# The steps of two merged attentions in a new written-out order

**Profiler page.** How to read it: one execution, slowest core, us unless ns; L and a number is a source line. 1 busy time by engine, 2 the same in 40 slices (tenths; PEclk the granted TensorE clock), 3 DMA queues, 4 the chain that set the end, 5 groups by cost and what they waited for, 6 DMA issues and landing times. The chain is left out here.

```text
span 1202.6 us, 15272 instructions
## 1 busy us (share of the span) xinstructions
PE 1003.4 (83%) x5709; PEld 638.6 (53%) x5709; DVE 657.1 (55%) x1012; ACT 533.9 (44%) x978; POOL 102.6 (9%) x90
## 2 busy tenths in 40 slices
PE   4768888888888887746999998168989989999898
PEld 2434445343233322324999998135547866554586
DVE  1523555755786780154667674445547337765643
ACT  1133443225675577213887875053325331334421
POOL 2200002002000100023000000610002030000200
PEclk8688989678999898567999999589989999999899
DMA  7774814082500000037676762201100072020001
GB/s 143 153 82 66 124 54 54 10 131 50 136 2 1 1 2 1 1 122 254 204 227 215 227 225 89 70 1 73 33 1 1 1 156 55 1 106 1 1 1 36
DMA packets 73466, 93.46 MB, mean 78 GB/s; under 512 B 18697, under 2 KB 53265, under 8 KB 73137
## 3 DMA queue, kind: packets, MB, share of 16 engines
q1 hardware_dynamic: 71216, 88.29, 30.0%
q0 software_dynamic: 1536, 4.20, 1.1%
q10 hardware_dynamic: 640, 0.00, 0.0%
HBM read 65.86 MB, written 17.30 MB: 69 GB/s over the span
## 5 line engine op out<-in xcount | busy, mean ns | idle before, releaser
L1022 DVE TENSOR_REDUCE negmax<-a_bank 128x2 f32<-128x1024 f32 (+2 forms) x240 | 259.2, 1112 | 64.0 <-PE a_bank L663 24.4
L1431 ACT ACTIVATE probs<-b_bank 128x512 f32<-128x512 f32 (+1 forms) x302 | 163.9, 589 | 197.5 <-PE b_bank L718 68.6
L743 PE MATMUL o_bank<-probs,vx 128*32 128x512 f32 (+2 forms) x636 | 137.9, 651 | 3.5 <-ACT probs L1431 3.5
L663 PE MATMUL a_bank<-arena_r 48*128 48x512 f32 (+3 forms) x384 | 88.0, 484 | 51.1 <-DVE negmax L1022 21.2
L718 PE MATMUL b_bank<-arena_r 50*128 50x512 f32 (+3 forms) x384 | 95.3, 493 | 22.6 <-ACT probs L1431 15.8
L718 PEld LDWEIGHTS b_bank<-arena_r 50*128 50x128 f32 x384 | 41.7, 205 | 110.8 <-ACT probs L1431 65.8
L663 PEld LDWEIGHTS a_bank<-arena_r 48*128 48x128 f32 x384 | 40.1, 205 | 96.0 <-DVE negmax L1022 39.4
L812 PE MATMUL b_bank<-parts_r,arena_r 128*128 128x256 f32 x720 | 89.2, 283 | 2.1 <-ACT probs L1489 1.4
L824 PE MATMUL a_bank<-arena_r 128*128 128x256 f32 x720 | 89.7, 285 | 0.0
L812 PEld LDWEIGHTS b_bank<-parts_r,arena_r 128*128 128x128 f32 x720 | 87.3, 191 | 2.9 <-ACT probs L1489 1.9
L824 PEld LDWEIGHTS a_bank<-arena_r 128*128 128x128 f32 x720 | 87.2, 192 | 0.0
(11 more groups left out here) (187 smaller groups left out, 1512.8 us busy)
## 6 DMA issues: line engine op xcount, KB each, us to landing
arena<-in_L_xattn_e_w SPq DMA_DIRECT2D x30, 1024.0 KB, 5.4
arena_r<-parts_r SPq DMA_DIRECT2D x96, 128.0 KB, 5.3
arena_r<-scratch_kr SPq DMA_DIRECT2D x24, 256.0 KB, 10.1
scratch_kr<-parts_r SPq DMA_DIRECT2D x8, 512.0 KB, 3.3
sent<-in_ctx SPq DMA_DIRECT2D x15, 256.0 KB, 4.0
oT<-sent SPq DMA_DIRECT2D x15, 256.0 KB, 4.1
arena_r<-scratch_k SPq DMA_DIRECT2D x24, 128.0 KB, 8.1
arena<-in_ctx SPq DMA_DIRECT2D x2, 1024.0 KB, 12.1
```

The lines of the kernel that those rows point to most:

```text
L663: mm = pe.matmul(pair[:, e * S:e * S + n], q, k, start=True, stop=not a.causal)
L743: mm = pe.matmul(o_bank[at:at + w, q0:S], v_head(a, v_tile(a, b, kt), g * a.G + j), p, start=(kt == 0), stop=(kt == a.KT - 1), tile_positi ...
L1022: dve.tensor_reduce(negmax[:, gi % 2, half, qt, j:j + a.per_job], scores, AX.X, ALU.max, negate=True).then_inc(*a_free.next(step))
L1431: act.activation(prob_bufs[n % ring][:, 0:w], b_slot(key)[:, 0:w], ACT.Exp, scale=a.scale)\
```

**Starting point.**

| what | before |
|---|---|
| median of three runs | 1194.67 us |
| profiled execution, its own time | 1204.34 us |
| span of the profiled execution | 1202.6 us |
| TensorE busy (PE) | 1003.4 us, 83% |
| VectorE busy (DVE) | 657.1 us, 55% |
| ScalarE busy (ACT) | 533.9 us, 44% |
| mean granted clock of TensorE | 0.89 |
| row maxima on VectorE (L1022), all | 240 of 1112 ns on average |
| exponentials into probs on ScalarE (L1431) | 302 of 589 ns on average |

**Task.**

```python
# layer 0: 16 heads of 16; softmax attention with biases
x = _layernorm(x + _attn(x, x, x, sa_w.., causal=True), ln1_g, ln1_b)            # "sa0"
x = _layernorm(x + _attn(x, ctx, ctx, ca_w.., causal=False), ln2_g, ln2_b)       # "ca0"
x = _layernorm(x + _moe(x, router, experts), ln3_g, ln3_b)                       # 8 experts, 2 per token
# layer 1: 4 heads of 64
x = x + _mha(x, x, ..);  x = x + _swiglu(x, ..)                                  # "sa1"
x = x + _mha(x, ctx, ..);  x = x + _swiglu(x, ..)                                # "ca1"
```

**Patch.** The order of layer 0 is no longer paced by a rule but written out as a string of 554 letters: M (a maximum, with its "parts" or "shift"), U (two units), P ("pv", with "evict" behind the last of a group), N ("norm"), L (the steps behind an attention, in order), X (context transposes, keys and values of "ca0") and Y (projections of the second batch entry for "sa0"). Each letter takes the next step of its own stream. The value and output projections of layer 0, which were one step for 512 tokens, become four steps of 128 tokens, each with an a_bank slot of its own; the residual sum is cut likewise. The context loads are issued between the first projections. The layer 1 order stays.

```diff
+ORDER = (
+    "MMMMMMMMMMMMMMMXMUMUYMUPMUMUYXYPUMMUPPMUMYXNUXMMMXPUMUMMMXPXUMUYPPMMYYUXNUPUMMUYPMUPMXUPMUMUXMPUMMMU"
+    "MPMUMNUMPPMNUMMMPUMXUMLPMUMLULLLPMLMXPXXLNLMLUMXUMMMLUMPUMMPUMMUMUMPUPMUMPMXUMMUMPUXXUNPMUXPMUMPUMMP"
+    "UMXPUNXMPMUNUMMUPMLUMUMPLMUMMUPMUMUMPUMUMPUXMUMMPMULMLMUMPLUXUMLPMUMUPUMMUPMUUMPUMUPMXLUMMPUMUNLMUPU"
+    "LUMPUMUMPUMXUMMPUNPMUUMUMMPUXMUPUMMUMPUMUPMMUUMPUMUMPMUMUPMMUMUPUMUNPMUXUMPUMXMUMPMUMUPUMLMUPUMMUPMU"
+    "NUMPUMLPUMLULLUMPMULUMPMULMPMUMUUMPUMMUPLUMMMUPUMUPUUMMPMUMUPUMMUPUMUPULMUPUMMUPUNUMPMUUMPMUMUMPUMUP"
+    "MUUPUMMUPUMUPUNUPUUPUUNPUUPUUPUUPUUPUUPUUPUPNLLLLLLLLL"
+)
+def first_layer():
+    groups = [(n, b, g) for n in ("sa0", "ca0") for b in range(B) for g in range(ATTENTIONS[n].H // ATTENTIONS[n].G)]
...
+        jobs = [[("max", n, b, h, qt, half)] for h in range(g * a.G, (g + 1) * a.G, a.per_job)
+                for qt in range(TB) for half in range(a.nk // S)]
+        if i:
+            jobs[1].append(("shift",) + groups[i - 1])
+        jobs[-1].append(("parts", n, b, g))
+        kinds["M"] += jobs
...
+                kinds["U"].append([("unit",) + units[k], ("unit",) + units[k + 1]])
+            kinds["P"].append([("pv", n, b, g, kt, first, len(units) - first)]
+                              + ([("evict", n, b, g)] if kt == a.KT - 1 else []))
+        kinds["N"].append([("norm", n, b, g)])
...
+            kinds["L"] += [[("heads", n, b)]] + [[("proj", n, b, t)] for t in range(TB)]
+            kinds["L"] += [[("stats", n, b)], [("centre", n, b)], [("turn", n, b), ("gain", n, b)]]
+            if n == "sa0":
+                kinds["L"] += [[("split", "ca0", "q", b, c)] for c in range(DC)]
+            elif b == 0:
+                kinds["L"] += [[("route", 0)]]
+    kinds["X"] += [[("turn_ctx", u)] for u in range(B * SE // S)]
+    kinds["X"] += [[("split", "ca0", "k", u, c)] for u in range(B * SE // S) for c in range(DC)]
+    kinds["X"] += [[("v", "ca0", u, t)] for u in range(B * SE // S) for t in range(TB)]
+    kinds["Y"] += [[("split", "sa0", x, 1, 0)] for x in "kq"] + [[("v", "sa0", 1, t)] for t in range(TB)]
+    kinds["Y"] += [[("split", "sa0", x, 1, 1)] for x in "kq"]
...
+    for kind in ORDER:
+        for step in next(each[kind]):
+            steps.append(step)
...
 def schedule():
...
-        start += [("split", "sa0", "k", 0, c), ("split", "sa0", "q", 0, c)]
-    start += [("turn_x", 1), ("v", "sa0", 0)]
-    start += [("load", "ctx0"), ("load", "ctx1"), ("load", "wca0")]
...
-    parts = {"A": segment(["sa0", "ca0"], inserts, 7)}
+        start += [("split", "sa0", "k", 0, c), ("split", "sa0", "q", 0, c), ("load", "ctx%d" % c)]
+    start += [("load", "wca0"), ("turn_x", 1)] + [("v", "sa0", 0, t) for t in range(TB)]
+    parts = {"A": first_layer()}
...
-            def project_tok(key, w, src, at):
+            def project_tok(key, w, src, at, tiles=range(TB)):
 
                 pair = take_a(key)
-                for t in range(TB):
+                for i, t in enumerate(tiles):
                     for c in range(DC):
-                        mm = pe.matmul(pair[:, t * D:(t + 1) * D], src[:, c, at + t * P:at + (t + 1) * P],
+                        mm = pe.matmul(pair[:, i * D:(i + 1) * D], src[:, c, at + t * P:at + (t + 1) * P],
                                        w[:, c, :], start=(c == 0), stop=(c == DC - 1))
                 mm.then_inc(*a_full.next(key))
...
-                    x = xtok[:, b * TB:(b + 1) * TB, :]
-                    y = pair[:, :].rearrange("p (t d) -> p t d", t=TB)
+                    x = xtok[:, b * TB + step[3], :]
+                    y = pair[:, 0:D]
                 dve.tensor_tensor(x, y, x, ALU.add).then_inc(*a_free.next(step))
```

More of the change, by code:

```diff
@@ L110 @@
 LAG = 2
+SA0_UNITS = B * 4 * 12
 def segment(names, inserts, lead):
@@ L133, in segment @@
         hs = range(g * a.G, (g + 1) * a.G, a.per_job)
-        halves = range(a.nk // S if a.layer == 0 else 1)
-        jobs = [("max", n, b, h, qt, k) for h in hs for qt in range(TB) for k in halves] + [("parts", n, b, g)]
+        jobs = [("max", n, b, h, qt, 0) for h in hs for qt in range(TB)] + [("parts", n, b, g)]
         if first:
@@ L150, in segment @@
         for i in range(unit_at[gi], unit_at[gi + 1]):
-            last = max(k for k in range(i, unit_at[gi + 1]) if units[k][3] == units[i][3]) if a.layer == 0 else i
-            part = (last + 1 - unit_at[gi]) / size
+            part = (i + 1 - unit_at[gi]) / size
             want = first_at[gi + 1] + int(np.ceil(part * (first_at[gi + 2] - first_at[gi + 1]))) + lead
@@ L160, in segment @@
                 held.append((i + LAG, 0, ("pv",) + units[i][:4] + (i + 1 - block, block)))
-            if a.layer and units[i][3] > 0:
+            if units[i][3] > 0:
                 held.append((i + LAG, 1, ("sum",) + units[i]))
@@ L168, in segment @@
                     held.append((i + 11, 3, ("proj", n, b)))
[L169 to L173, removed]
             for x in sorted(x for x in held if x[0] <= i):
@@ new lines, in first_layer @@
+def first_layer():
+    groups = [(n, b, g) for n in ("sa0", "ca0") for b in range(B) for g in range(ATTENTIONS[n].H // ATTENTIONS[n].G)]
+    kinds = {kind: [] for kind in "MUPNLXY"}
+    units = []
+    for i, (n, b, g) in enumerate(groups):
+        a = ATTENTIONS[n]
+        jobs = [[("max", n, b, h, qt, half)] for h in range(g * a.G, (g + 1) * a.G, a.per_job)
[4 more added lines that the diff above has]
+        kinds["M"] += jobs
+        for kt in range(a.KT):
+            first = len(units)
+            for j in a.units_of(kt):
+                units.append((n, b, g, kt, j, len(units)))
+            for k in range(first, len(units), 2):
+                kinds["U"].append([("unit",) + units[k], ("unit",) + units[k + 1]])
+            kinds["P"].append([("pv", n, b, g, kt, first, len(units) - first)]
+                              + ([("evict", n, b, g)] if kt == a.KT - 1 else []))
+        kinds["N"].append([("norm", n, b, g)])
+    kinds["M"].append([("shift",) + groups[-1]])
+    for n in ("sa0", "ca0"):
+        for b in range(B):
+            kinds["L"] += [[("heads", n, b)]] + [[("proj", n, b, t)] for t in range(TB)]
[9 more added lines that the diff above has]
+    kinds["Y"] += [[("split", "sa0", x, 1, 1)] for x in "kq"]
+    behind = {units[1]: [("load", "rows")], ("split", "ca0", "q", 1, 1): [("load", "wsa1")],
+              ("sa0", B - 1, 3, TB - 1, 1, SA0_UNITS - 1): [("stack", "ca0", "k", u, c) for u in (2, 3) for c in range(DC)]}
+    fills = {("pv", "ca0", t // 8, t // 2 % 4, t % 2 * 4): ("fill", t) for t in range(SLOTS)}
+    each, steps = {kind: iter(of) for kind, of in kinds.items()}, []
+    for kind in ORDER:
+        for step in next(each[kind]):
+            steps.append(step)
+            steps += behind.get(step[1:] if step[0] == "unit" else step, [])
+            if step[:5] in fills:
+                steps.append(fills[step[:5]])
+    assert not any(list(of) for of in each.values())
+    return groups, {u[-1]: u for u in units}, steps
@@ L735, in product @@
                         pe.wait_ge(*act_done.when(("evict",) + before(name, b, g)))
-                    once("a_free", a_free, ("v", name, (b + 1) * a.nk // S - 1))
+                    once("a_free", a_free, ("v", name, (b + 1) * a.nk // S - 1) + (() if a.layer else (TB - 1,)))
                 pe.wait_ge(*b_free.when(("unit", SEGMENT[name], n0 + block - 1)))
@@ L772, in output_projection @@
             def output_projection(step):
-                _, name, b = step
+                name, b = step[1:3]
                 pe.wait_ge(*a_free.when(("heads", name, b)))
                 w = wset[ATT_NO[name] % 2][:, 3]
-                (project_T if ATTENTIONS[name].layer else project_tok)(step, w, oT, 0)
+                if ATTENTIONS[name].layer:
+                    project_T(step, w, oT, 0)
+                else:
+                    project_tok(step, w, oT, 0, step[3:])
             def turn_normalised(step):
@@ L926, in _ @@
                 elif kind == "v":
-                    _, name, u = step
+                    name, u = step[1:3]
                     src = source(name, ATTENTIONS[name].nk != S, u)
-                    project_tok(step, wset[ATT_NO[name] % 2][:, 2], src, u * S)
+                    tiles = step[3:] if ATTENTIONS[name].layer == 0 else range(TB)
+                    project_tok(step, wset[ATT_NO[name] % 2][:, 2], src, u * S, tiles)
                 elif kind == "max":
@@ L991, in split, with values @@
                        .then_inc(*a_free.next(key))
-            def values(name, u):
+            def values(name, u, *piece):
                 a = ATTENTIONS[name]
-                key = ("v", name, u)
+                key = ("v", name, u) + piece
                 dve.wait_ge(*a_full.when(key))
@@ L999, in values @@
                     dve.wait_ge(*load["bias_rows" if name == "sa0" else "rows"].when("all"))
-                    if (name, u) == ("sa0", 0):
```

(12 more changed lines are left out.)

**Estimate beforehand.** The prediction took TensorE to bound layer 0: 30 us from waits plus 5 from the clock minus 10 charged gave 25 us, so 1170 us, shaded to 1174 us, with a range of 1145 to 1197 us.

**After the run.** Change in run time: -3.3%.

| | before | after |
|---|---|---|
| median | 1194.73 us (4 runs, 1192.45 to 1198.78) | 1156.08 us (4 runs, 1149.12 to 1159.26) |
| ratio | | 0.9665, interval 0.9613 to 0.9717 |
| span of the profiled execution | 1202.6 us | 1147.4 us |
| end of the merged attentions (second router logits) | 523.4 us | 469.6 us |
| TensorE busy up to that end, of 2560 matmuls | 411.4 us | 384.2 us |

The kernel became 38.6 us faster. All of it lies in the stage that was reordered: behind it the two profiled executions take 679.2 us (1202.6 - 523.4) and 677.8 us (1147.4 - 469.6). These two lie further apart than the medians (1204.34 and 1149.12 us), so the trace shows 53.8 us in the stage, where the medians show 38.6.

What follows compares the result with a forecast made beforehand.

Steps and rivals of the forecast that it cites:

- TensorE bounds the stage, with gaps that come from order: Layer 0, 50 to 450 us: TensorE is busiest nearly everywhere, 42 of 50 us typically; its gaps come from step order.
- About half of the 62 us of those waits: TensorE's layer 0 waits for maxima (21.2 us), exponentials (15.8 and 5.6), split keys and queries (19.2): the order saves 30 us.
- Steadier filling may return about 5 us: Layer 0: fuller TensorE work raises the clock from 0.68 and 0.71 in two slices, returning about 5 us.
- The slice that the prediction called well filled: The slice from 300 to 350 us before the change, where the clock was 1.00.
- Four-piece projections take more a_bank turns among the maxima: Layer 0 projections: extra a_bank turns, together with TensorE standing when the order overtakes a transfer, cost 10 us.
- The transfer that TensorE overtakes: Layer 0: a fixed order that overtakes a transfer makes TensorE stand; part of the 10 us charge.
- The 4 us taken off for caution: The forecast time was shaded from 1170 to 1174 us because halving the waits was a guess.
- The bare tail stays: End of layer 0's attentions: score units behind the last maximum remain, as long as the 450 us slice; no gain counted.
- some twenty score units: The prediction's count of score units left behind the last maximum in the new string.
- The way to the other side: Layer 0: a projection or norm too early holds TensorE, few waits of 10.1 us, 1206 us; slower by over 0.2%: 0.20.

**Why the prediction was right, and where it was not.**

The prediction said 1174 us, between 1145 and 1197, and faster; measured were 1156.1 us. The direction, the stage and the kind of gain held; the gain of 38.6 us was nearly twice the 20.7 us forecast, because two terms were wrong.

**The main cause** is the order of the steps. TensorE walks the list in order, and in layer 0 it feeds two other engines: VectorE, which takes the row maxima, and ScalarE, which takes the exponentials. With all the code of the change but the old order of the steps, the kernel had a ratio of 0.990 to the one before (1185.3 us); with the new order it has 0.967. The intervals do not meet, so the order is worth some 28 of the 40 us that the ratio of 0.967 makes; the rest comes with the projections in pieces and the earlier context loads, which no run parts in the old order.

The traces show how. The new order deals maxima, score units and products in turn, with the projections and layer norms placed among them. TensorE's idle time in the stage fell from 112.0 to 85.4 us, and ScalarE's two longest rows of waits for scores from 129.8 to 78.0 us. TensorE's busy time for the same 2560 matmuls fell from 411.4 to 384.2 us, as the granted clock rose from 0.84 to 0.90. So half of what the two traces show is less standing and half a higher clock; in the median runs the clock makes about a third, by the estimate given below with the clock. What in the order keeps the clock up is shown only in part.

That the order of maxima and units matters is shown by two runs. With the projections and layer norms at their new places and only the maxima, units, products and group norms in their old order, the ratio was 0.989, 0.022 or 27 us worse than the change. With the new order as it is, but the maxima moved ahead of the units between every two products, the kernel took 1240.4 us: 84 us more than the change by the medians, 81 by the ratios. VectorE's wait for the scores of a maximum rose there from 22.6 to 85.5 us. This second run also bunches the units more than the old order did, so its loss is not the price of bunched maxima alone.

**That neither half suffices** is shown for these strings. The old order of maxima, units and products with the projections and layer norms at their new places had 0.989, no better than the old order with projections in pieces (0.990); the new alternation with those steps at their old places had 1.000. Both together give 0.967. In the first the waits for maxima stayed (19.9 us); in the second they halved (10.7 us), but one maximum stood 10.4 us for a transfer and the waits on ScalarE rose to 34.4 us. How much of either loss is a misfit of the merged string stays open: an alternation fitted to the old places was not tried, nor places fitted to the old alternation.

**"TensorE bounds the stage, with gaps that come from order"** held, though VectorE and ScalarE come close behind: between 300 and 400 us after, TensorE is busy 86 us, VectorE 82 and ScalarE 71. The stage ends later than the prediction read it: the merged attentions ended at 523.4 us before, not near 510, and the experts of layer 0 come behind.

**"About half of the 62 us of those waits"** held nearly in sum, but not in parts. Those four waits fell by 25.6 us, to 36.2, against 30 forecast. Waits for maxima fell by 13.3 us and those behind split keys and queries by 18.9, while those on ScalarE rose by 6.6.

**"Steadier filling may return about 5 us"**, through the clock, was mis-sized. The slice that the prediction called well filled, at 1.00, had 41.7 of 50 us of TensorE work, and the slice at 0.68 had 42.1, so the busy share did not tell the clock. In the two profiled executions the same matmuls were busy 27 us less. These two exaggerate it, as they lie 55.2 us apart and the medians 38.6. Over 19 runs of the kernel before, the time goes from 1190.8 us at a mean clock of 0.902 to 1206.1 us at 0.885, 9 us for each 0.01; the median clock was 0.896 before and 0.911 after, which makes about 13 us, an estimate from these runs. Before, the clock fell to 0.50, the lower of its two levels (1.2 of 2.4 GHz), at 218 us, behind four microseconds in which TensorE was busy 2.35 of 4 us on a run of maxima, and stayed there until 254 us. The Trainium skill, page "TensorE: Matmul & The Clock Gate", section "A second HAM failure mode: psum-queue depth-cycling", tells of a kernel whose clock went up and down because TensorE idled briefly, again and again, between groups of matmuls. The trace agrees with it in the short gaps ahead of the fall (busy 1.34 and 1.01 of 2 us from 214 to 218 us, then a clock of 0.54 and 0.50); of an up and down it shows one fall and one return in this stretch. When two long runs of maxima were put into the new order, the clock fell to 0.50 behind each of them, where the change has 1.00, and the time rose by 4 to 9 us. But the runs of maxima alone are not the cause: with them dealt out in the old order the clock still fell to 0.59 between 230 and 240 us, and the time fell by only 6 to 8 us.

**"Four-piece projections take more a_bank turns among the maxima"**, for which 10 us were charged, is the step that failed, by its sign. Outside the four waits named above, TensorE's idle time in the stage went from 50.2 to 49.2 us, so nothing of the charge shows. The old order with the projections in pieces, and the context loads earlier, was faster by a ratio of 0.990, 12 us. The new order with whole projections took 1171.6 us, 16 us more than with pieces (11 us by the ratios, in intervals that overlap). With the four pieces kept but run side by side it took 1168.3 us, so in the new order the pieces seem to pay mostly by what passes between them; that is likely, and not clear of the noise. The transfer that TensorE overtakes, the other half of the charge, came true in one wait of 6.9 us.

**The sum.** The waits gave 26 us where 30 were forecast, the clock about 13 where 5 were, and the charge of 10 did not come: some 39 us in place of 25. That this meets the 38.6 us measured is partly luck, as the waits are those of one pair of executions and the 13 us an estimate. The 4 us taken off for caution went the wrong way.

**"The bare tail stays"** held nearly. Behind the last maximum, which ended at 451.6 us before and 407.4 us after, the stage took 71.8 us and takes 62.2. So 44 of the 54 us in the trace were gained ahead of the last maximum. The "some twenty score units" of the prediction are twenty letters U behind the last M, which makes forty units; the old order has 24 letters there. The tail's clock is low in both: 0.66 over its length before, 0.72 after.

The way to the other side, an early step that holds TensorE at 10 us a time, did happen, but in a run with a changed order and not in the change: the one maximum that stood 10.4 us with the projections, transposes and layer norms at their old places.

**What to carry to other kernels.**

Where an in-order engine feeds two others through few buffers, look not at its busy share alone but at whether both receivers work in the same stretch: 36.6 us of ScalarE in a hundred, beside 65.5 us in the next hundred, was a sign that order was to be gained; after the change it was 58.2 us. Deal the steps of the two streams in turn. The new string has at most three maxima in a row behind its start, for two a_bank slots, and mostly one. Two long runs put into it cost 4 to 9 us; bunching maxima and units throughout cost 81 to 84 us. Long steps on the shared buffers are worth cutting so that others can pass between, though here that gain is not clear of the noise. Such an order pays as a whole: the new places with the old alternation gained nothing over the old order in pieces, and the new alternation with the old places gained nothing at all.

**What was not expected of the hardware.**

TensorE kept half the clock while it was mostly busy: from 222 to 254 us before, at 0.50, it was busy 28.3 of 32 us, and 2.00 of 2 us in each window from 230 to 238 us, and the clock came back only at 254 to 256 us. And the mean clock of one and the same kernel differs from run to run by enough to hide a small effect: it lay between 0.883 and 0.902 in 19 runs, whose times lay 15.3 us apart.
